# Lift of a two-layer graph network: centring folded into the second weight, squares taken by ScalarE from PSUM

### What does this kernel compute?

```python
def layer0(x, adj, W, B):                 # sens(r) = exp(-2 (1/r - 1)^2), zero where r >= 1
    return where(adj < 1, exp(-(1/adj - 1)**2 / 0.5), 0) @ (x @ W + B)

x  = layernorm(x + layer0(x, adj, W0, B0))
h  = proj(mobius_matvec(W1, x))           # x @ W1.T, with norms of x and of the product, artanh, tanh
h  = proj(mobius_add(h, proj(expmap0(b1))))
xt = logmap0(h)                           # the "tangent" that the second layer multiplies with
s  = adj @ xt
y  = proj(expmap0(relu(logmap0(proj(expmap0(s))))))
out = layernorm(x + y)
```

### What was edited?

The second weight's columns `w1c_sb` are multiplied once, ahead of all rows, with the centring matrix. TensorE then makes the centred row (`turned`) and the product (`mx_out`) one after the other from the same `o_t`, behind `layer0(i, 0)`; the transpose and the second visit of TensorE are gone. The factor of the layernorm is multiplied into `q(9)` and into the norms afterwards. ScalarE squares both PSUM tiles at its place 1; VectorE's copies of both tiles to SBUF, its two squarings and the copy of the transposed tile are gone, and it reads PSUM at `k == 11` and `k == 28`. The later steps of the lift move to earlier places. In the plan `early_jobs` the lift's times are changed too.

```diff
-PLACE, MX_SLACK, W_SLACK = 5.68, 0.0, 7.0
+PLACE, W_SLACK = 5.68, 7.0
...
-    lift = {0: 0.9, 5: 0.5, 6: 0.9}
+    lift = {0: 2.0}
...
-            if k % NB == 6:
-                start = max(start, ready + 0.7) + lift[6]
-                if start > ready + place + MX_SLACK:
-                    return False
-            start = max(start, ready) + product + (lift[k % NB] if k % NB in (0, 5) else 0.0)
+            start = max(start, ready) + product + lift.get(k % NB, 0.0)
...
-                if b == 4:
+                if b == 1:
+                    act.wait_ge(o_turned, i + 1)
+                    nc.scalar.activation(sq[:, :, :], turned[:, :, :], ACT.Square)
+                    nc.scalar.activation(mx[:, :, :].rearrange("p (k t) f -> p k t f", k=2), mx_out[:, :, :, 0:P],
+                                         ACT.Square).then_inc(squares_ready, 1)
+                if b == 3:
                     act.wait_ge(var_ready, i + 1)
-                    chained(nc.scalar.activation(q(1), q(0), ACT.Ln, scale=1.0 / P, bias=LN_EPS), i * 2 + 3)
+                    chained(nc.scalar.activation(q(1), q(4), ACT.Ln, scale=1.0 / P, bias=LN_EPS), i * 2 + 3)
                     nc.scalar.activation(q(2), q(1), ACT.Exp, scale=-0.5).then_inc(rstd_ready, 1)
-                if b == 10:
+                if b == 6:
                     act.wait_ge(norms_ready, i + 1)
-                    chained(nc.scalar.activation(q(6, 2), q(4, 2), ACT.Ln), i * 2 + 4)
+                    chained(nc.scalar.activation(q(6, 2), q(14, 2), ACT.Ln), i * 2 + 4)
                     nc.scalar.activation(q(8), q(6), ACT.Exp, scale=0.5)
                     nc.scalar.activation(q(9), q(7), ACT.Exp, scale=-0.5).then_inc(roots_ready, 1)
-                if b == 11:
+                if b == 7:
...
-                if b == 14:
+                if b == 12:
...
-                if b == 15:
+                if b == 13:
...
+                dve.wait_ge(fold_done, 1)
+                v.tensor_copy(w1c_sb[:, :], mx_ps[:, 1, 0:P + 1]).then_inc(fold_ready, 1)
...
                 if k == 4:
-                    dve.wait_ge(o_turned, i + 1)
-                    mark(v.tensor_copy(row[:, :, :], turned[:, :, :]))
+                    dve.wait_ge(squares_ready, i + 1)
+                    v.tensor_reduce(q(4), sq[:, :, :], AX, ALU.add).then_inc(var_ready, 1)
                 if k == 5:
-                    after_mark()
-                    mark(v.tensor_tensor(sq[:, :, :], row[:, :, :], row[:, :, :], ALU.mult))
-                if k == 6:
-                    after_mark()
-                    v.tensor_reduce(q(0), sq[:, :, :], AX, ALU.add).then_inc(var_ready, 1)
+                    mark(v.tensor_reduce(q(5), mx[:, :, :], AX, ALU.add))
+                    v.tensor_copy(s[:, 17, :].rearrange("p (k t) -> p k t", k=2), mx_out[:, :, :, P])
                 if k == 8:
                     dve.wait_ge(rstd_ready, i + 1)
-                    v.tensor_scalar(q(30), q(0), 1.0 / P, LN_EPS, ALU.mult, ALU.add)
+                    v.tensor_scalar(q(30), q(4), 1.0 / P, LN_EPS, ALU.mult, ALU.add)
                     mark(v.scalar_tensor_tensor(q(31), q(2), -0.5, q(2), ALU.mult, ALU.mult))
                 if k == 9:
                     mark(v.scalar_tensor_tensor(q(3), q(30), 1.5, q(2), ALU.add, ALU.mult))
                 if k == 10:
                     after_mark()
-                    v.tensor_tensor(row[:, :, :], row[:, :, :], wide(3), ALU.mult).then_inc(x1_ready, 1)
-                    mark(v.tensor_tensor(q(30), q(0), q(3), ALU.mult))
+                    link(v.tensor_tensor(q(31), q(3), q(3), ALU.mult))
+                    both = q(31).to_broadcast([P, 2, T])
+                    link(v.tensor_tensor(q(14, 2), q(4, 2), both, ALU.mult))
+                    v.tensor_scalar(q(14, 2), q(14, 2), MIN_NORM2, None, ALU.max).then_inc(norms_ready, 1)
                 if k == 11:
-                    after_mark()
-                    link(v.tensor_tensor(q(31), q(30), q(3), ALU.mult))
-                    v.tensor_scalar(q(4), q(31), MIN_NORM2, None, ALU.max)
+                    v.tensor_tensor(row[:, :, :], turned[:, :, :], wide(3), ALU.mult).then_inc(x1_ready, 1)
                 if k == 13:
-                    dve.wait_ge(x1_turned, i + 1)
-                    v.tensor_copy(x1_t[:, :, :], turned[:, :, :]).then_inc(x1t_ready, 1)
-                if k == 15:
-                    dve.wait_ge(mx_done, i + 1)
-                    v.tensor_copy(s[:, 17, :].rearrange("p (k t) -> p k t", k=2), mx_out[:, :, :, P])
-                    mark(v.tensor_copy(mx[:, :, :].rearrange("p (k t) f -> p k t f", k=2), mx_out[:, :, :, 0:P]))
-                if k == 16:
-                    after_mark()
-                    mark(v.tensor_tensor(sq[:, :, :], mx[:, :, :], mx[:, :, :], ALU.mult))
-                if k == 17:
-                    after_mark()
-                    mark(v.tensor_reduce(q(31), sq[:, :, :], AX, ALU.add))
-                if k == 18:
-                    after_mark()
-                    v.tensor_scalar(q(5), q(31), MIN_NORM2, None, ALU.max).then_inc(norms_ready, 1)
-                if k == 20:
                     dve.wait_ge(roots_ready, i + 1)
                     v.tensor_scalar(q(10), q(8), ART_MAX, None, ALU.min)
                     v.tensor_tensor(q(11), q(7), q(6), ALU.subtract).then_inc(clip_ready, 1)
-                if k == 22:
+                    mark(v.tensor_tensor(q(9), q(9), q(3), ALU.mult))
+                if k == 16:
...
-                if k == 28:
+                if k == 25:
...
-                if k == 31:
+                if k == 28:
                     after_mark()
                     hb_wide = hb[:, :].unsqueeze(1).to_broadcast([P, T, P])
-                    v.tensor_tensor(mx[:, :, :], mx[:, :, :], wide(22), ALU.mult)
-                    link(v.tensor_tensor(sq[:, :, :], hb_wide, wide(23), ALU.mult))
+                    v.tensor_tensor(mx[:, :, :].rearrange("p (k t) f -> p k t f", k=2), mx_out[:, :, :, 0:P],
+                                    wide(22).rearrange("p (k t) f -> p k t f", k=2), ALU.mult)
+                    mark(v.tensor_tensor(sq[:, :, :], hb_wide, wide(23), ALU.mult))
+                if k == 29:
+                    after_mark()
                     v.tensor_tensor(tan[:, i, :, :], mx[:, :, :], sq[:, :, :], ALU.add).then_inc(tan_ready, 1)
...
-            def lift(i, b):
-                if b == 0:
-                    pe.wait_ge(o_ready, i + 1)
-                    for t in range(T):
-                        last = mm(turned[:, t, :], o_t[:, t, :], center_sb[:, :], start=True, stop=True)
-                    last.then_inc(o_turned, 1)
-                if b == 5:
-                    pe.wait_ge(x1_ready, i + 1)
-                    for t in range(T):
-                        last = nc.tensor.transpose(turned[:, t, :], row[:, t, :], eye_sb[:, :])
-                    last.then_inc(x1_turned, 1)
-                if b == 6:
-                    pe.wait_ge(x1t_ready, i + 1)
-                    for t in range(T):
-                        last = mm(mx_out[:, t // 2, t % 2, :], x1_t[:, t, :], w1c_sb[:, :], start=True, stop=True)
-                    last.then_inc(mx_done, 1)
+            def lift(i):
+                pe.wait_ge(o_ready, i + 1)
+                for t in range(T):
+                    mm(turned[:, t, :], o_t[:, t, :], center_sb[:, :], start=True, stop=True)
+                for t in range(T):
+                    last = mm(mx_out[:, t // 2, t % 2, :], o_t[:, t, :], w1c_sb[:, :], start=True, stop=True)
+                last.then_inc(o_turned, 1)
...
-                    if not first and b in (5, 6):
-                        lift(i - 1, b)
                     layer0(i, b, odd, first)
                     if not first and b == 0:
-                        lift(i - 1, b)
+                        lift(i - 1)
...
+            mm(mx_ps[:, 1, 0:P + 1], center_sb[:, :], w1c_sb[:, :], start=True, stop=True).then_inc(fold_done, 1)
+            pe.wait_ge(fold_ready, 1)
...
-                if r == 0:
-                    lift(NB - 1, m)
-                elif 2 * m - LAND_TENSOR in LAND_FROM:
+                if m == 0:
+                    lift(NB - 1)
+                if 2 * m - LAND_TENSOR in LAND_FROM:
```

More of the change, by code:

```diff
@@ L127 @@
 PRE_LINKS = 8
-LIFT_LINKS = 26
+LIFT_LINKS = 23
 def gnn_kernel(nc, x_cols, adj, w0, b0, w1, w1_cols, b1, eye, center, x1_dram, part_dram, out):
@@ L235, in gnn_kernel @@
         o_turned = sem("o_turned")
+        squares_ready = sem("squares_ready")
         var_ready = sem("var_ready")
@@ L238, in gnn_kernel @@
         x1_ready = sem("x1_ready")
-        x1_turned = sem("x1_turned")
-        x1t_ready = sem("x1t_ready")
-        mx_done = sem("mx_done")
+        fold_done = sem("fold_done")
+        fold_ready = sem("fold_ready")
         norms_ready = sem("norms_ready")
@@ L449, in lift @@
                     nc.scalar.activation(q(14), q(11), ACT.Exp, scale=0.5).then_inc(art_ready, 1)
```

(16 more changed lines are left out.)

### Where does the old version spend its time?

One profiled execution on the slowest core, in us unless ns is written; L12 is line 12 of the kernel. 1 busy time (PEld: TensorE's weight loads), 2 busy tenths in 40 slices (PEclk: granted clock), 3 DMA queues, 4 the chain that ended last, 5 costly groups with the idle time before them and its releaser, 6 DMA issues.

```text
span 1950.2 us, 15165 instructions
## 1 busy us (share of the span) xinstructions
PE 1810.7 (93%) x4959; PEld 903.7 (46%) x4959; DVE 1692.3 (87%) x1903; ACT 1670.0 (86%) x1379; POOL 76.5 (4%) x126
## 2 busy tenths in 40 slices
PE   6877779798999898999999999999999999999995
PEld 3423324343444343444444444444444566666663
DVE  6998999999998999998989998999994687877787
ACT  8999999999999999999999999999992465555554
POOL 0000000000000000000000000000000000000001
PEclk9999989899999999999999999999999999999997
DMA  8555556676767666666666575666757999999993
GB/s 348 194 181 192 195 208 234 222 272 238 295 252 270 218 261 237 232 255 256 243 236 251 209 260 205 240 248 222 260 220 260 332 365 365 359 384 371 372 347 115
DMA packets 76063, 508.32 MB, mean 261 GB/s; under 512 B 9312, under 2 KB 10208, under 8 KB 18016
## 3 DMA queue, kind: packets, MB, share of 16 engines
q1 hardware_dynamic: 66240, 475.49, 65.4%
q0 software_dynamic: 9760, 31.99, 4.7%
HBM read 491.45 MB, written 15.99 MB: 260 GB/s over the span
## 4 chain that ended last, share of the span: by engine, by line
PE 43%; ACT 31%; DVE 13%; issue 12%; DMA 0%; SPq 0%; ACTq 0%; DVEq 0%; POOL 0%
PE acc L899 16%; ACT wt L418 10%; ACT wt L430 10%; ACT wt L424 8%; PE acc L993 7%; PE acc L928 7%; PE acc L940 3%; DVE wt L610 3%; PE acc L983 3%; DVE pair_lo L791 3%; PE acc L985 3%; PE acc L984 3%; DVE wt L604 2%; ACT pair_hi L494 1%; DMA pair<-in_adj 0%
## 5 line engine op out<-in xcount | busy, mean ns | idle before, releaser
L899 PE MATMUL acc<-wt,msg 128*128 128x512 f32 x2048 | 943.9, 609 | 97.3 <-DVE wt L610 97.3
L604 DVE SCALAR_TENSOR_TENSOR wt<-pair,wt 128x2048 f32<-128x2048 f32 x256 | 586.1, 2289 | 106.3 <-ACT wt L424 103.8
L899 PEld LDWEIGHTS acc<-wt,msg 128*128 128x128 f32 x2048 | 390.8, 195 | 602.4 <-issue 478.9
L610 DVE SCALAR_TENSOR_TENSOR wt<-pair,wt 128x2048 f32<-128x2048 f32 x256 | 584.7, 2284 | 0.0
L418 ACT ACTIVATE wt<-pair 128x2048 f32<-128x2048 f32 x256 | 485.3, 1896 | 9.3 <-PE acc L899 8.2
L424 ACT ACTIVATE wt<-wt 128x2048 f32<-128x2048 f32 x256 | 488.2, 1907 | 5.3
L430 ACT ACTIVATE wt<-wt 128x2048 f32<-128x2048 f32 x256 | 485.0, 1895 | 0.0
L791 DVE TENSOR_TENSOR pair_lo<-pair,pair_hi 128x1024 fp32r<-128x1024 f32 x174 | 210.1, 1219 | 76.7 <-ACT pair_hi L494 75.5
L928 PE MATMUL acc<-pair,tan 128*128 128x512 f32 x504 | 226.6, 592 | 0.0
L993 PE MATMUL acc<-pair,tan 128*128 128x512 f32 x440 | 196.2, 592 | 0.0
L494 ACT ACTIVATE pair_hi<-pair 128x1024 fp32r<-128x1024 f32 x174 | 174.8, 1048 | 16.3 <-PE acc L985 13.7
(11 more groups left out here) (156 smaller groups left out, 740.0 us busy)
## 6 DMA issues: line engine op xcount, KB each, us to landing
pair<-in_adj SPq DMA_DIRECT2D x398, 1024.0 KB, 5.6
other<-in_adj SPq DMA_DIRECT2D x51, 1024.0 KB, 6.9
early_sums<-part POOLq DMA_DIRECT2D x29, 256.0 KB, 5.5
part<-early_sums POOLq DMA_DIRECT2D x29, 256.0 KB, 6.7
x_in<-in_x_cols POOLq DMA_DIRECT2D x16, 256.0 KB, 5.8
tan<-in_x_cols SPq DMA_DIRECT2D x4, 1024.0 KB, 13.4
x_rows<-row POOLq DMA_DIRECT2D x16, 256.0 KB, 3.3
x_in<-x_rows POOLq DMA_DIRECT2D x16, 256.0 KB, 6.3
```

The costliest lines, as they stand in the source:

```text
L604: v.scalar_tensor_tensor(buf, pair[b % NA][:, :, :], 0.5, buf, ALU.subtract, ALU.mult).then_inc(z_ready, 1)
L610: v.scalar_tensor_tensor(buf, pair[b % NA][:, :, :], 1.0, buf, ALU.is_lt, ALU.mult).then_inc(w_ready, 1)
L899: last = mm(acc0[odd][:, :], msg[:, b, t, :], wt[b % NX][:, t, :], start=(b == 0 and t == 0), stop=(b == NB - 1 and t == T - 1))
```

### How fast was the old version?

| what | value |
|---|---|
| time, median of 3 runs | 1952.87 us (1952.82 to 1952.93) |
| span of the profiled execution | 1950.2 us |
| busy TensorE / VectorE / ScalarE | 1810.7 (93%) / 1692.3 (87%) / 1670.0 (86%) us |
| ScalarE busy in 100 to 500 us | 396.06 of 400 us, TensorE 333.50 |
| ScalarE busy in 500 to 1000 us | 489.29 of 500 us, TensorE 483.53 |
| ScalarE busy in 1470 to 1950 us (last stage) | 235.85 of 480 us, TensorE 455.61 |
| granted clock of TensorE, 1000 to 1420 us | 1.00 |

### What did the forecast say?

ScalarE was taken to set the first stage's pace: 1.3 + 7 + 1.5 less 1.8 makes about 8 us a row, 120 us over fifteen rows, with perhaps 2 us back from the last lift. Forecast 2070 us, range 2035 to 2095.

### What happened to the run time?

Slower: a run takes 6.5% more time than it did.

The changed kernel takes 2079.41 us (2079.08 to 2080.06, 4 runs) against 1952.9 us before (1952.82 to 1954.08, 4 runs): a ratio of 1.0646, interval 1.0631 to 1.0661. It is 126.5 us slower.

What follows compares the result with a forecast made beforehand.

Steps and rivals of the forecast that it cites:

- Which engine bounds the rows: First stage: ScalarE sets the pace, busy 411.92 of 420 us; the five passes taken off VectorE lie on neither ScalarE nor TensorE.
- The wait of 7 us a row: ScalarE's place 1, before the squares: stands still at least 6.2 us for a product behind layer0, 8.1 in one row; 7 taken.
- Two further requests, 1.5 us a row: VectorE's steps 13 and 25, now behind a mask and asked for one place later: up to 1 us each, 1.5 a row.
- The squares' work, 1.3 us a row: Two added squarings of 128x512 on ScalarE, 0.63 us each, 1.26 us in each row.
- The old idle time given back, 1.8 us a row: ScalarE's idle time already in each row of some 92 us, about 1.8 us, is lost and offsets the added waits.
- The last stage, 2 us less: After the rows: the last lift, shorter by some passes, may give back 2 us; early jobs about as many as before.
- The predicted 8 us a row: Each first-stage row gains 1.3 + 7 + 1.5 and loses 1.8 of idle time: about 8 us, 120 us over fifteen rows.
- The rival, a lead made good from idle time (1948 us): TensorE catches up, ScalarE recovers from idle time, a few more early jobs, shorter last lift: 1948 us; faster by over 0.2%: 0.04.

### Why was the prediction right, and which of its terms were off?

The prediction named 2070 us (2035 to 2095) and slower with a chance of 0.94; 2079.41 us was measured. Its mechanism held; the sizes of several terms did not, and their errors partly cancelled. (A row is one of the 16 blocks of the first stage, and a lift is the chain of small steps that turns a finished row into its tangent tile while the next row runs; 15 of the 16 lifts run inside a row. ScalarE goes through each row in 16 places, with three passes of 1.9 us for each tile, and steps of the lift stand between them.)

**The main cause.** ScalarE, which sets the pace of the first stage, was given a wait that it cannot fill. It must square a product that TensorE makes only behind the first `layer0` product of the row. That one needs the exponential that ScalarE has just finished, and only one pass of 1.9 us lies between. The two runs that isolate it agree in direction and roughly in size. With a wait for the centred row alone added to the kernel before, at the same place and with no work, the kernel took 2052.49 us instead of 1953.88. With the squares moved one place later in the changed kernel, and nothing else, it took 1990.6 us instead of 2079.41. Neither run touches the plan of early tiles of its kernel. In the changed kernel's trace ScalarE stands still there for 102.1 us in 15 rows.

**Which engine bounds the rows: right, but not for the reason given.** The prediction took ScalarE as the pace and what is taken off VectorE as worthless. It called TensorE "close behind" with 416.19 us busy of 420, but ScalarE had 411.92: by busy time TensorE was ahead, and these two numbers do not decide between them. The runs do. VectorE lost 47 us of busy time and the kernel got slower. The squares done twice, which is work for ScalarE alone, made it 15.1 us slower in 15 rows. And the rows also became longer where TensorE has time to spare (333.50 us busy of the 400 from 100 to 500 us in the kernel before): the first eight by 8.3 us in the mean, from one centring to the next.

**The wait of 7 us a row: right.** It measured 6.8 us. The lower bound of 6.2 us was the chain of mask, `layer0`, centring and product, less one logarithm. Ten rows lie just above it, at 6.5 to 6.6 us, since the mask starts 0.4 to 0.6 us after the exponential. In the other five TensorE was still at the old row's last product when the mask was ready, and they waited 7.0 to 7.8 us; this backlog was not in the prediction. The 7 was taken between 6.2 and the 8.1 us of one row of the kernel before without a reason of its own, so that it is this close is partly luck: those 8.1 us held a mask that starts 1.9 us late, behind the old lift, and in the changed kernel that lift ends earlier.

**Two further requests, 1.5 us a row: too small.** ScalarE asks for two small results of VectorE that come behind a mask. These waits measured 16.3 and 15.6 us in the changed kernel, 2.1 us a row. With both asked for one place later, beside the squares at their later place, the kernel took 1962.47 us instead of 1990.6.

**The squares' work, 1.3 us a row: too large.** The sum took their two durations; the next pass begins 0.97 us after the first square does, and the run with doubled squares shows 1.0 us a row.

**The old idle time given back, 1.8 us a row: too large.** The prediction let all the idle time go that it read in one stretch, 1000 to 1420 us. Over the 15 rows ScalarE was idle 39.5 us before and 155.3 us after, of which 134.0 us are the three new waits. So 18.2 us of the old 39.5 were given back, 1.2 us a row, and the rest stayed.

**The last stage, 2 us less: too small.** From the last centring to the end the kernel took 6.1 us less. The changed plan places 116 tiles early instead of 114, so the last stage multiplies 140 and not 142. TensorE was busy there 440.0 of 464.4 us before and 434.4 of 458.0 after, 5.6 us less, about as much as the gain. The last lift's final step started 16 us earlier after its centring (20.1 against 36.0 us), so most of that did not show in the time. How the 6.1 us split between the two was not tried.

The terms in the trace, over the 15 rows: waits 102.1 + 16.3 + 15.6 and 15.6 us more busy time of ScalarE make 149.6 us; less 18.2 of old idle time makes 131.4 us. That is an account of where ScalarE's time went and adds up by itself; the runs above are what shows that the waits and the squares were on the path. With 1.7 us ahead of the rows and 6.1 us less behind them it gives the 127 us by which the spans differ. The predicted 8 us a row were 8.8.

**The rival, a lead made good from idle time (1948 us): refuted.** One part of it came true: the plan placed two more early tiles. But ScalarE was busy 97% of the rows (1331.1 of 1370.6 us) and had only 39.5 us of idle time in all, against new waits of 134 us. The 8.8 us a row are the mean of all 15 rows.

### What carries over to other kernels?

Before work is moved to the engine that sets the pace, follow its input back: if the chain goes through other engines to an instruction that this same engine has just finished, the whole round trip counts (here 8.3 us in most rows, from the end of the exponential to the first square), less the work that stands between in program order (here one pass of 1.8 us). The remedy is distance, not less work: the squares one place later gave back 88.8 us, and two small requests moved in the same way 28.1 us. The work taken off VectorE, which had idle time, gained nothing here by itself: with all three waits eased the kernel was still 0.4% slower than before. The pace-setting engine had two squares more in each row and still waited 1.6 us for the first of them.

### What did the runs show of the hardware?

The wait also lowered TensorE's clock: with a wait of ScalarE alone added to the kernel before, the mean granted clock fell from 0.981 to 0.964. Busy times by stretch in the changed kernel, columns as in the earlier trace rows (from:to, length, then PE, PEld, DVE, ACT, POOL; the third number from the end is the granted clock):

```profile
1206.00:1213.00 7.00, 7.00 (x18) 3.17 (x17) 4.76 (x3) 3.15 (x2) 0.00 (x0) 1.00 0.41 150
1213.00:1217.00 4.00, 3.92 (x21) 2.53 (x20) 0.00 (x0) 0.05 (x1) 0.00 (x0) 1.00 0.77 279
1217.00:1222.00 5.00, 0.00 (x0) 0.00 (x0) 2.13 (x1) 5.00 (x5) 0.00 (x0) 0.76 0.43 184
1222.00:1226.00 4.00, 0.30 (x1) 0.33 (x2) 4.00 (x5) 3.97 (x3) 1.07 (x2) 0.50 0.27 102
1226.00:1240.00 14.00, 14.00 (x29) 6.06 (x29) 12.94 (x11) 13.94 (x10) 0.54 (x1) 0.86 0.36 112
1240.00:1290.00 50.00, 50.00 (x117) 22.06 (x117) 41.21 (x46) 46.46 (x38) 1.30 (x2) 1.00 0.70 260
```

TensorE had nothing to do from 1217 to 1225.7 us (its longest wait for a mask was 8.8 us). The granted clock was 1.00 ahead of that (2.4 GHz), 0.76 and then 0.50 in the idle stretch (0.50 is 1.2 GHz), 0.86 in the 14 us after it and 1.00 from 1240 us. Over the 15 rows it was 0.95 against 0.98 before, and the mean product of `layer0` 621 against 609 ns. The Trainium skill, page "TensorE: Matmul & The Clock Gate", section "What's actually happening", states that the two clock levels are 1.2 and 2.4 GHz and that the array falls to the lower one when it idles; the trace agrees. In the changed kernel the clock was no main cause. TensorE was at full speed when the path ran through it: from the start of the row's first `layer0` product to the start of the centring it took 3.4 to 3.5 us in all 15 rows. It also came back to a mean of 0.985 when the squares were asked for one place later. That it can reach the path is shown by the kernel before with the wait added: in one of its rows that product, behind idle stretches of 2.2 and 2.6 us of TensorE, took 6.77 us at a granted clock of 0.50 to 0.55 instead of 3.70, and ScalarE's wait there was 10.1 us.

ScalarE's square of 128x512 takes 597 and 592 ns from PSUM and 630 ns from SBUF (the squares of the lift and those of the last stage in the changed kernel), some 35 ns less. The Trainium skill, page "VectorE: DVE Perf Modes", section "The TRN2 errata — SBUF-src ops pay a fixed extra latency per instruction", gives ScalarE 172 fixed cycles from PSUM and 224 from SBUF at 1.2 GHz; an estimate from these figures is 43 ns less from PSUM, and the traces, with 35 ns, agree in sign and roughly in size.
